# Gate exponentials of two FFNs moved to GpSimd, bias columns placed behind the gate, one weight load moved up the queue

**Profile.** One profiled execution on the slowest core, in us unless ns is written; L12 is line 12 of the kernel. 1 busy time (PEld: TensorE's weight loads), 2 busy tenths in 40 slices (PEclk: granted clock), 3 DMA queues, 4 the chain that ended last, 5 costly groups with the idle time before them and its releaser, 6 DMA issues.

```text
span 394.8 us, 6416 instructions; the slowest of 8 cores (383.2 to 394.8 us)
## 1 busy us (share of the span) xinstructions
PE 350.5 (89%) x2396; PEld 211.4 (54%) x2402; DVE 207.0 (52%) x548; ACT 181.3 (46%) x367; POOL 99.5 (25%) x149
## 2 busy tenths in 40 slices
PE   7899987795899988899988999999749998999884
PEld 3244543254432335789954666666538963555463
DVE  4985015843464623754539456545471138885244
ACT  3156734930464656533445433434244424666341
POOL 3212920221210106920020654454250002000000
PEclk9999998999865899999999899999978999999999
DMA  7799930049900043000090000000500000000000
GB/s 160 166 262 301 330 108 16 0 91 229 334 1 2 2 112 76 2 2 0 17 392 18 2 0 2 0 2 1 190 6 0 2 0 2 0 2 2 2 0 15
DMA packets 10691, 28.09 MB, mean 71 GB/s; under 512 B 1627, under 2 KB 5284, under 8 KB 10276
## 3 DMA queue, kind: packets, MB, share of 16 engines
q1 hardware_dynamic: 10228, 26.83, 23.2%
q10 hardware_dynamic: 432, 0.85, 1.0%
HBM read 26.18 MB, written 1.44 MB: 70 GB/s over the span
## 4 chain that ended last, share of the span: by engine, by line
PE 64%; DVE 11%; ACT 8%; issue 7%; DMA 3%; POOL 2%; SPq 1%; POOLq 0%; DVEq 0%; ACTq 0%
PE ps L821 10%; PE ps L1206 7%; PE ps L836 6%; PE ps L433 6%; PE ps L446 5%; PE ps L432 5%; PE ps L1238 4%; PE ps L416 3%; DMA attn_w<-in_attn_w 2%; PE ps L391 2%; PE ps L114 2%; PE ps L1074 2%; PE ps L1184 2%; PE ps L381 2%; ACT pbuf L566 2%
## 5 line engine op out<-in xcount | busy, mean ns | idle before, releaser
L821 PE MATMUL ps<-xn,weights_a 128*128 128x256 f32 x192 | 46.4, 393 | 8.2 <-ACT pbuf L859 5.5
L566 ACT ACTIVATE pbuf<-ps 128x512 f32<-128x512 f32 x80 | 44.2, 595 | 19.4 <-PE ps L433 19.2
L608 DVE CUSTOM_DVE_ANT_0 junk<-ps,masks 128x512 bf16<-128x512 f32 x64 | 41.1, 688 | 17.3 <-PE ps L416 17.1
L433 PE MATMUL ps<-qs,ks 98*128 98x256 bf16 (+1 forms) x192 | 43.6, 296 | 0.6 <-ACT pbuf L566 0.5
L821 PEld LDWEIGHTS ps<-xn,weights_a 128*128 128x128 f32 x192 | 36.3, 196 | 13.5 <-issue 7.2
L1284 ACT ACTIVATE pbuf<-ps 128x512 f32<-128x512 f32 x32 | 19.1, 597 | 36.3 <-PE ps L1206 36.3
L114 PE MATMUL ps<-identb 128*128 128x512 bf16 (+1 forms) x115 | 31.6, 398 | 2.5 <-DVE ps L1859 2.5
L446 PE MATMUL ps<-pbuf,vs 128*9 128x256 f32 x384 | 30.7, 405 | 2.6 <-ACT turn L570 2.6
L1206 PE MATMUL ps<-weights_b,ks 128*128 128x256 f32 (+1 forms) x128 | 31.3, 388 | 0.0
L1309 POOL TENSOR_TENSOR sc<-pbuf 128x512 f32<-128x512 f32 x15 | 19.0, 1269 | 39.4 <-ACT pbuf L1284 39.2
L549 ACT ACTIVATE qs<-ps 98x512 bf16<-98x512 f32 x24 | 14.3, 597 | 30.1 <-PE ps L391 30.1
(11 more groups left out here) (249 smaller groups left out, 603.0 us busy)
## 6 DMA issues: line engine op xcount, KB each, us to landing
weights_a<-in_ffn_w SPq DMA_DIRECT2D x8, 512.0 KB, 13.4
weights_a<-in_ffn_w SPq DMA_DIRECT2D x2, 2048.0 KB, 10.0
ks<-k_slots SPq DMA_DIRECT2D x9, 384.0 KB, 7.2
wide<-in_wide_w SPq DMA_DIRECT2D x1, 2048.0 KB, 26.1
weights_b<-in_ffn_w SPq DMA_DIRECT2D x4, 512.0 KB, 26.5
weights_a<-in_ffn_w1a SPq DMA_DIRECT2D x4, 512.0 KB, 8.5
weights_a<-in_ffn_w1b SPq DMA_DIRECT2D x4, 512.0 KB, 9.9
k_slots<-kparts SPq DMA_DIRECT2D x9, 128.0 KB, 2.4
```

The costliest lines, as they stand in the source:

```text
L433: ins = pe.matmul(o, c.ks[0:R, h, kc * P:kc * P + P], c.qs[0:R, n, :], start=not extra, stop=True)
L566: act.activation(c.pT[g % 2][:, n % GROUP, 2 * hf:2 * hf + 2, :], scores, ACT.Exp).then_inc(s["exped"].sem, 1)
L608: dve.tensor_tensor_reduce(c.junk[:, k, :], c.ps[2 * (u % 2) + k][:, :], other[q], 1.0, -3.4e38, ALU.add, ALU.max, c.mx[:, q, n:n + 1]).th ...
L821: ins = pe.matmul(c.ps[i % 4][:, g * S:g * S + S], w[:, e, f * P:f * P + P], c.xnT[:, :], start=True, stop=True)
```

**Old kernel.**

- time, median of 3 runs: 397.61 us (395.2 to 397.97)
- the profiled execution: its own time: 397.02 us
- its span on the slowest core (core 2): 394.8 us; the other cores 383.2 to 390.4 us
- busy PE / DVE / ACT / POOL: 350.5 / 207.0 / 181.3 / 99.5 us
- chain that ended last: PE 64%, DVE 11%, ACT 8%, issue 7%, DMA 3%, POOL 2%
- mean granted clock of core 2; of the others: 0.952; 0.965 to 0.987

**Reference program.**

```python
# second FFN (layer 1): 8 experts, all computed ("dense"), two weighted
logits = xn @ Wg + bg
vals, idx = jax.lax.top_k(logits, 2)
topk_w = jax.nn.softmax(vals, axis=-1)
we = jnp.sum(jax.nn.one_hot(idx, E) * topk_w[..., None], axis=-2)
y = jax.nn.silu(xf @ W1a_e + b1a_e) * (xf @ W1b_e + b1b_e) @ W2_e + b2_e
acc = acc + w_e[:, None] * y

# third FFN (layer 2): the same gate, and
h = jax.nn.gelu(flat @ W1e + b1e, approximate=False)
out = h @ W2e + b2e

# fourth attention: K, V from the context; a bias (256 x 512) on the logits
logits = jnp.einsum('btnh,bfnh->bnft', k, q) + bias
```

**Patch.** The exponentials of the layer 1 and layer 2 gates leave ScalarE; GpSimd computes them as e to the power of the shifted logit, from a tile filled with e. In the gated FFN that power stands ahead of the bf16 copy of K on GpSimd (which waits until it is done), in the other ahead of the split of the bias columns (which waits until the gate's weights are done). The load of the fourth attention's weights stands ahead of K's slots in SyncE's queue. Four warming matmuls ahead of norm 2's transposes are gone.

```diff
--- before.py
+++ after.py
@@ -703,6 +703,13 @@
                             c.gw[:, self.layer, :], start=True, stop=True)
         ins.then_inc(s["logits"].sem, 1)
 
+    def gpsimd(self, pool):
+
+        s = self.s
+        pool.wait_ge(*s["shifted"].at(1))
+        pool.tensor_tensor(self.pr[:, :, :], self.core.euler[:, :].rearrange("p (t e) -> p t e", t=QC), self.lg[:, :, :], ALU.pow
+                           ).then_inc(s["exped"].sem, 1)
+
     def exponentials(self, act):
         s = self.s
         act.wait_ge(*s["shifted"].at(1))
@@ -857,8 +864,6 @@
 
                     wait(act, s["down"], (e - 1) * QC)
                     act.activation(self.h[e % 2][:, f, :], c.ps[i % 4][:, 0:S], ACT.Gelu, bias=self.column(0, e, f)).then_inc(s["h_ready"].sem, 1)
-            if e == 0:
-                self.gate.exponentials(act)
             if e == 2:
                 self.gate.scalar_bias(act, c.ps[7])
 
@@ -1504,7 +1509,7 @@
         c.ctxT = sb("ctxT", [P, S2])
         c.ident, c.identb, c.ones = sb("ident", [P, P]), sb("identb", [P, P], BF16), sb("ones", [P, P])
         c.idle = sb("idle", [P, 1])
-        c.half, c.tri = sb("half", [P, QC]), sb("tri", [P, EXPERTS, EXPERTS])
+        c.half, c.euler, c.tri = sb("half", [P, QC]), sb("euler", [P, QC * EXPERTS]), sb("tri", [P, EXPERTS, EXPERTS])
         c.iota_i, c.iota = sb("iota_i", [P, CAP + 1], I32), sb("iota", [P, CAP + 1])
         c.own = sb("own", [P, GROUP])
         c.cols, c.rows = sb("cols", [P, NCOLS]), sb("rows", [P, NROWS])
@@ -1578,11 +1583,12 @@
 
         misc = {n: Sig(sem(n)) for n in ["x_in", "ctx_in", "cols_in", "rows_in", "made", "iotas", "ones_made", "mask_in", "mcol_in", "kmask_in", "gw_in", "wide_in",
                                          "cidx_in", "adapt_in", "frow_in", "fcol_in", "own", "shift_rows", "mrow_done", "mcol_done", "attn_vo_in",
-                                         "fcol_ch", "fcol_done", "bqk_mm", "bqk_done", "w_turned", "cleared", "vs_ones", "ones_row", "zero", "kd_zeros", "picks", "wdec_zero", "stored"]}
+                                         "fcol_ch", "fcol_done", "bqk_mm", "bqk_done", "w_turned", "cleared", "vs_ones", "ones_row", "zero", "kd_zeros", "picks", "wdec_zero", "stored", "euler_made"]}
         m = misc
         c.ctx_in, c.cols_in, c.rows_in, c.made, c.kmask_in, c.gw_in, c.wide_in = (m[n] for n in (
             "ctx_in", "cols_in", "rows_in", "made", "kmask_in", "gw_in", "wide_in"))
         c.cidx_in, c.frow_in, c.own_done, c.shift_rows, c.attn_vo_in = m["cidx_in"], m["frow_in"], m["own"], m["shift_rows"], m["attn_vo_in"]
+        c.euler_made = m["euler_made"]
         c.mask_in, c.mcol_in = m["mask_in"], m["mcol_in"]
         c.mrow_done, c.mcol_done, c.fcol_done = m["mrow_done"], m["mcol_done"], m["fcol_done"]
         c.bqk_done, c.w_turned = m["bqk_done"], m["w_turned"]
@@ -1657,11 +1663,11 @@
                     sp.dma_start(b0[:, part], dram["ffn1_w2"][:, part]).then_inc(ffn_sig[1][k].sem, 16)
                 sp.wait_ge(*at0.s2_done)
                 sp.dma_start(c.kmask[:, :], dram["key_mask"].to_broadcast([P, S2])).then_inc(c.kmask_in.sem, 16)
+                sp.wait_ge(*at0.s["added"].at(QC))
+                load(c.attn_w[3][:, :, :], "attn_w3", c.attn_w_in[3])
                 kv1.sync_out(sp)
                 kv1.sync_in(sp)
                 kv1.sync_rest(sp)
-                sp.wait_ge(*at0.s["added"].at(QC))
-                load(c.attn_w[3][:, :, :], "attn_w3", c.attn_w_in[3])
 
                 sp.wait_ge(*f0.done)
                 for k in range(4):
@@ -1698,6 +1704,7 @@
                 pool.affine_select(out=c.ident[:, :], in_=c.ident[:, :], compare_op=ALU.not_equal, fill=1.0,
                                    base=0, pattern=[[-1, P]], channel_multiplier=1).then_inc(c.made.sem, 1)
                 pool.memset(c.half[:, :], -0.5).then_inc(c.made.sem, 1)
+                pool.memset(c.euler[:, :], float(np.e)).then_inc(c.euler_made.sem, 1)
                 pool.memset(c.ones[:, :], 1.0).then_inc(c.made.sem, 1)
 
                 pool.iota(c.iota_i[:, :], pattern=[[1, CAP + 1]], base=0, channel_multiplier=0).then_inc(c.iotas.sem, 1)
@@ -1736,6 +1743,9 @@
                 at1.project_gpsimd(pool)
                 at1.gpsimd(pool)
                 n3.gpsimd(pool)
+                pool.wait_ge(*c.euler_made.at(1))
+                f1.gate.gpsimd(pool)
+                pool.wait_ge(*f1.gate.s["exped"].at(1))
                 kv2.gpsimd_16(pool)
                 at2.gpsimd_zero(pool)
                 pool.wait_ge(*at2.s["zeroed"].at(1))
@@ -1745,6 +1755,8 @@
                 pool.wait_ge(*at2.done)
                 pool.memset(c.wdec, 0.0).then_inc(m["wdec_zero"].sem, 1)
                 n5.gpsimd(pool)
+                f2.gate.gpsimd(pool)
+                pool.wait_ge(*f2.gate.s["weighed"].at(1))
                 chain = Chain(pool, m["fcol_ch"])
                 pool.wait_ge(*m["fcol_in"].at(16))
                 rest = sc[:, :].rearrange("p (k q) -> p k q", k=KC)
@@ -1782,7 +1794,7 @@
                 f0.tensor(pe)
                 kv3.tensor(pe)
                 kv3.tensor_v(pe)
-                n2.tensor(pe, (c.ps[7], 4))
+                n2.tensor(pe)
                 keep_warm(c, pe, c.ps[7], 3)
                 at1.project(pe)
                 at1.tensor(pe)
```

**Outcome.** The kernel after took 383.57 us (median of 4 runs, 379.82 to 388.54), beside 396.4 us before (393.05 to 397.97). The profiled execution took 381.63 us; its spans by core are 372.0 to 379.9 us, before 383.2 to 394.8 us.

The account below looks back on a forecast made before the run. The prediction took TensorE, 64% of the span in the chain that ended last, as the bound and counted its idle time: 4.7 + 1.3 + 7.3 - 1.5 = 11.8 us off 397.6 gives 385.8 us, range 381 to 391.5.

Parts of the forecast that it names:

- The three stretches: Where TensorE stands still: ahead of the second attention 4.7 us, gated FFN 1.3 us, Gelu FFN 7.3 us.
- a low clock stays, or falls on another core: Core 2, slices 12 and 13: its low clock was expected to remain or move to another core; no size given.
- The load ahead of K's slots: Ahead of the second attention: early weight load saves 4.0 us of TensorE's idle time; warming matmuls taken out, 0.7 us.
- The term for the warming matmuls: Ahead of the second attention: four matmuls gone save 0.7 us, since the norm's own steps partly refill that room.
- The gated FFN: ScalarE is rid of two table loads, so the 1.31 us idle ahead of expert 2 closes: 1.3 us.
- The Gelu FFN: TensorE's idle time and slow matmuls mostly go, 5.5 + 1.8 = 7.3 us, with 1.5 us taken off for the power.
- The step that named the slowed comparison: Gelu FFN: VectorE's comparison took 2.22 us beside GpSimd's bias columns, ScalarE waited, TensorE idled 5.54 us; 5.5 us saved.
- the clock behind the idle time: Gelu FFN: 8 matmuls took 3.75 us against 1.97 earlier, at granted clock 0.62; 1.8 us saved.
- The allowance for the power: FFN gates: a 16-element power takes some 4 us, TensorE waits about 2 us for gate weights; 1.5 us off.
- The other side: Both FFNs: power costs 10 us or more, VectorE and TensorE wait, some 402 us; slower by over 1%, chance 0.04.

**Why the prediction was right, and where it was not.**

The main cause of the gain is the order of work in two queues: GpSimd's, and SyncE's DMA queue. The order on GpSimd alone (the bf16 copy of K behind the gated FFN's exponentials, the split of the bias columns behind the Gelu FFN's gate weights), with the exponentials left on ScalarE, took the Gelu FFN from 35.87 to 29.16 us and the gated FFN from 41.66 to 40.65 us; the load of the fourth attention's weights moved alone ahead of the second attention's K slots took the stretch between the routed FFN and the second attention's projection from 8.54 to 3.52 us. That is 6.71 + 1.01 + 5.02 = 12.7 of the 13.2 us. With that order in place, the exponentials as powers on GpSimd add 0.5 us, in the gated FFN alone.

**What the time hangs on.** The prediction looked for places where TensorE stands still, found three and took their sum of 11.8 us off 397.6 us, for 385.8 us. The three stretches gave 13.2 us, and the kernel took 383.57 us, ratio 0.9634 (0.9562 to 0.9707), which is 396.4 x 0.0366 = 14.5 us. The interval stands for 11.6 to 17.4 us, so the 13.2 us lie in it; the 1.3 us beyond them are in no stretch, and no run assigns them. The method held: no other stretch moved by more than 0.52 us in the median of the cores. The forecast that a low clock stays, or falls on another core, held too: before, it lengthened core 2's second attention to 55.93 us, after, core 1's first attention to 61.13 us.

**The load ahead of K's slots.** Predicted 4.0 us for TensorE's idle time, which GpSimd's copy of the late weights ended, and 0.7 us for the four warming matmuls taken out; measured 5.0 us, all of it the load's. The wait was named rightly; that 4.7 comes near 5.0 is partly luck, for two errors cancelled. The term for the warming matmuls was wrong: with the load moved and those four kept the stretch took 3.52 us, with them gone 3.53. They stood in time that TensorE spends waiting for the norm once the load is early. In their place a term was missing: the fourth attention's K and V matmuls, which come right behind the idle time, ran at half clock for most of it on six of the eight cores. On core 0 before, the granted clock was 1.00 up to the end of the idle time and 0.53 in the 3.6 us behind it (1.2 GHz nearly throughout, where 1.00 is 2.4 GHz), and the two groups took 3.9 us against 2.1 with the load moved. The Trainium skill, "TensorE: Matmul & The Clock Gate", Part 1, has the array fall to 1.2 GHz after idle time; the trace agrees, with 0.53 behind 3.80 us of it. On cores 4 and 5 the idle time was only 1.78 and 1.53 us, and the clock behind it stayed at 1.00. So the 5.0 us are a median of gains of 1.6 to 5.8 us by core, and the 4.0 us of the prediction were core 2's.

**The gated FFN.** Predicted 1.3 us because ScalarE is rid of two table loads; measured 1.52 us. The size was near, but the reason given was incomplete, so the nearness is partly luck. With the K copy on GpSimd placed behind the exponentials and both table loads kept, the stretch gave back 1.01 us and the idle time fell from 1.31 to 0.30 us: three of VectorE's comparisons, about 0.6 us each, had run beside GpSimd's copies, and took 0.29 us without them. Taking the exponential and its table loads off ScalarE as well gave the other 0.5 us. The comparisons and the load back of the Silu table (1.28 us) stood behind each other on the way to the matmuls that waited, so either could shorten the wait; what the loads' end alone would bring, with GpSimd's copies left beside the comparisons, no run shows.

**The Gelu FFN.** Predicted 7.3 us (TensorE's idle time, and the slow matmuls behind it) less 1.5 for a power that might take 4 us, 5.8 in all; measured 6.71 us net. The step that named the slowed comparison was right, and the clock behind the idle time belonged in the sum. That part was somewhat too small: the old wait and the slow matmuls cost 6.71 + 0.95 = 7.7 us, where 0.95 us is the wait that the kernel after has. On core 0 the low clock reached past the 8 matmuls, to the two transposes behind them, which took 0.63 us against 0.38 after. The allowance for the power was too large: the power takes 2.90 us and TensorE waits 0.95 us for the gate's weights. But that wait is as long as the one that the load back of the Gelu table leaves (0.88 us), so the powers bring nothing here: with the exponentials on ScalarE and the new order the stretch takes 29.15 us, with the powers 29.16 us. With the powers kept and the bias columns put back ahead of them it took 36.11 us, as long as before, though ScalarE loads no table there. The prediction did not tell the order's share from the powers'.

How the comparison was slowed is seen in the kernel before, core 0, with GpSimd's and VectorE's rows side by side:

```profile
276.57 1.05 POOL L1751 CAST wide<-wide 128x1024 bf16<-128x1024 f32 x1 [4.32 <-DMA wide<-in_bias_cols]
276.75 1.01 DVE L735 TENSOR_TENSOR pbuf<-gate_lg 128x128 f32<-128x128 f32 x1
...
277.70 2.13 POOL L1753 TENSOR_TENSOR sc<-wide 128x1024 f32<-128x1024 f32 x1
277.80 2.18 DVE L736 TENSOR_TENSOR pbuf<-pbuf,tri 128x128 f32<-128x128 f32 x1
279.89 1.04 POOL L1754 CAST wide<-sc 128x1024 bf16<-128x1024 f32 x1
280.01 1.06 DVE L737 TENSOR_TENSOR pbuf<-pbuf 128x128 f32<-128x128 f32 x1
281.01 2.12 POOL L1756 TENSOR_TENSOR wide<-sc,wide 128x1024 bf16<-128x1024 f32 x1
281.11 0.28 DVE L738 TENSOR_REDUCE gate_rank<-pbuf 128x16 f32<-128x128 f32 x1
281.43 1.73 DVE L739 TENSOR_TENSOR gate_lg<-gate_lg,gate_top 128x16 f32<-128x16 f32 x1
...
285.39 3.75 PE L821 MATMUL ps<-xn,weights_a 128*128 128x256 f32 x8 [5.80 <-ACT pbuf L859]
```

Each of VectorE's operations on two SBUF tensors (276.75, 277.80, 280.01, 281.43 us) ends 0.03 to 0.15 us behind the GpSimd operation beside it, whatever its own size: 128x128 takes 1.01, 2.18 and 1.06 us, and a subtraction of 16 elements takes 1.73. GpSimd's own durations are the same with and without VectorE's comparisons beside it (1.04 and 2.13 us in the kernel after). The reduction with one input (281.11 us) takes its usual 0.28 us beside the same GpSimd operation. The Trainium skill, "SBUF — State Buffer", section "SBUF: two separate sides", calls the port pair that both engines use "an exclusive lock, not a bandwidth split", taken by a VectorE operation with two SBUF inputs against a GpSimd operation that reads SBUF. The rows agree on both counts. GpSimd's next operation starts 0.1 to 0.2 us ahead of VectorE's next each time, so VectorE pays for GpSimd's whole chain of 1.05 + 2.13 + 1.04 + 2.12 = 6.3 us, and ScalarE's exponential and Gelu, then TensorE (5.80 us idle at 285.39 us, 3.75 us for matmuls of 1.97), pay behind it.

**The other side.** The way to a slower kernel, a power that takes 10 us or more, did not come about: 2 elements a partition take about 0.70 us and 16 take 2.90, from which (2.90 - 0.70) / 14 = 0.16 us for each element more is an estimate.

What stays open: what throws single cores into a low clock for a stretch (48.6 to 55.9 us in the second attention, in the kernel before and in three of the variants alike). Nothing in the change bears on it, and it was not tried.

**What to carry to other kernels.**

When a short chain of small VectorE operations stands between TensorE and its next work, look at what GpSimd runs in the same microseconds; large work there on SBUF tensors that nobody needs yet can cost the chain that work's whole length, and one wait that puts it behind the chain may bring all that a rewrite of the chain brings. A load in an ordered DMA queue goes ahead of transfers that wait for compute, if its own buffer is free. Count the matmuls that run at half clock behind a long idle gap of TensorE, and read on each core whether they do, and take no gain from warming matmuls that stand where TensorE will wait anyway.

**What the hardware showed that was not expected.**

A power on GpSimd costs about 0.70 us for 128x2 and 2.90 us for 128x16 in f32, by far more for each element than a subtraction there (2.13 us for 128x1024). A VectorE subtraction of 16 elements with two SBUF inputs took 1.73 us beside GpSimd, a tenfold of its 0.17. An idle gap of TensorE of 0.9 us left the granted clock at 1.00, both in the kernel after, where the transposes behind it took 0.38 us, and with GpSimd's order changed alone, where the 8 matmuls behind it took 1.97 us; in the kernel before, gaps of 1.53 us on core 5 and 1.78 us on core 4 left it at 1.00 too. Behind 5.80 us it was 0.50, and the 8 matmuls took 3.75 us.
